# Causal attention with exact-split scores on one Trainium2 core: the mask of the second score pass done by penalty rows and a select on GpSimd instead of mask products on TensorE

**Trace summary.** How to read it: one execution, slowest core, us unless ns; L and a number is a source line. 1 busy time by engine, 2 the same in 40 slices (tenths; PEclk the granted TensorE clock), 3 DMA queues, 4 the chain that set the end, 5 groups by cost and what they waited for, 6 DMA issues and landing times.

```text
span 592.2 us, 12819 instructions
## 1 busy us (share of the span) xinstructions
PE 483.3 (82%) x3854; PEld 373.3 (63%) x3855; DVE 331.5 (56%) x912; ACT 294.1 (50%) x455; POOL 243.6 (41%) x323
## 2 busy tenths in 40 slices
PE   4689999999999963699999990699734999999930
PEld 2434545454555452699999990456534999899930
DVE  5676777777777358344444444525775444444422
ACT  3442555555555823466666650444314666666600
POOL 4451221212121205377777753000035577677622
PEclk9775999999999975699999995689755999999985
DMA  4544333333331201111121114000011112111234
GB/s 117 142 133 122 103 80 106 102 100 93 98 113 55 73 2 75 25 46 51 46 50 50 46 38 151 0 1 0 2 75 24 34 46 50 42 50 50 47 92 138
DMA packets 28099, 39.48 MB, mean 67 GB/s; under 512 B 7032, under 2 KB 18872, under 8 KB 27816
## 3 DMA queue, kind: packets, MB, share of 16 engines
q1 hardware_dynamic: 22704, 28.40, 16.3%
q0 software_dynamic: 5248, 10.75, 7.3%
q10 hardware_dynamic: 120, 0.00, 0.0%
HBM read 27.20 MB, written 11.53 MB: 65 GB/s over the span
## 4 chain that ended last, share of the span: by engine, by line
PE 65%; DVE 13%; issue 6%; DMA 5%; POOL 5%; ACT 4%; ACTq 0%; SPq 0%; POOLq 0%; DVEq 0%
PE PS L416 10%; PE PS L424 10%; PE PS L432 10%; PE PS L1155 7%; PE PS L1194 6%; PE PS L1178 6%; PE PS L1184 2%; DVE XW L198 2%; PE PS L1159 2%; DMA G<-xn_dram,gidx 2%; PE PS L663 2%; POOL y_dram L575 2%; DMA SCR<-y_dram 2%; DVE cmax L1328 2%; PE PS L407 1%
## 5 line engine op out<-in xcount | busy, mean ns | idle before, releaser
L1328 DVE TENSOR_REDUCE cmax<-PS 128x1 f32<-128x384 f32 (+3 forms) x176 | 110.7, 641 | 39.5 <-PE PS L1159 36.1
L1073 ACT ACTIVATE SCR<-PS 128x1024 f32<-128x1024 f32 (+1 forms) x96 | 81.6, 880 | 75.7 <-PE PS L1184 75.1
L524 DVE TENSOR_TENSOR hs<-hs,PS 128x512 f32<-128x512 f32 x78 | 53.6, 688 | 91.5 <-PE PS L424 91.5
L486 ACT ACTIVATE wcur<-WE 128x1024 f32 x78 | 82.6, 1058 | 44.2 <-PE PS L424 34.1
L575 POOL DMA_INDIRECT y_dram<-ytile,sidx x78 | 79.9, 1024 | 56.5 <-PE PS L407 32.8
L568 POOL DMA_INDIRECT G<-xn_dram,gidx x78 | 80.3, 1029 | 28.5 <-issue 23.2
L416 PE MATMUL PS<-xt,wcur 128*128 128x128 f32 x624 | 85.8, 282 | 0.0
L424 PE MATMUL PS<-xt,wcur 128*128 128x128 f32 x624 | 84.3, 279 | 0.0
L432 PE MATMUL PS<-WE,hs 128*128 x624 | 82.6, 275 | 1.3 <-DVE ytile L540 1.3
L416 PEld LDWEIGHTS PS<-xt,wcur 128*128 128x128 f32 x624 | 79.3, 199 | 0.0
L424 PEld LDWEIGHTS PS<-xt,wcur 128*128 128x128 f32 x624 | 78.2, 197 | 0.0
(11 more groups left out here) (171 smaller groups left out, 613.0 us busy)
## 6 DMA issues: line engine op xcount, KB each, us to landing
QA<-q_dram SPq DMA_DIRECT2D x16, 288.0 KB
KA<-k_dram SPq DMA_DIRECT2D x48, 96.0 KB
SCR<-y_dram SPq DMA_DIRECT2D x16, 256.0 KB, 5.0
xn_dram<-XW SPq DMA_DIRECT2D x2, 1088.0 KB, 4.0
WE<-wg SPq DMA_DIRECT2D x8, 256.0 KB, 2.7
WE<-wu SPq DMA_DIRECT2D x8, 256.0 KB, 2.8
WE<-wd SPq DMA_DIRECT2D x8, 256.0 KB, 2.9
k_dram<-WE SPq DMA_DIRECT2D x12, 128.0 KB
```

Source lines behind the costliest of these rows:

```text
L486: nc.scalar.activation(wcur[par][:, :], WGU[:, ds(off, 2 * HID)], ACT.Copy).then_inc(s["w"], 1)
L1073: nc.scalar.activation(PT[par][:, a0:a0 + na, SEG[kb]:SEG[kb] + n], src, ACT.Exp).then_inc(exp_done, 1)
L1328: nc.vector.reduce_max(cmax[hg % 2][:, a0:a0 + na, i], PS[:, (NM * hg + k) % 2, 0:na * n].rearrange("p (a n) -> p a n", a=na), AX.X).then_ ...
```

**Old kernel.**

- time, 3 runs: 596.01 us median (590.41 to 596.31)
- the profiled execution: 593.99 us, its span 592.2 us
- PE / DVE / ACT / POOL busy, share of the span: 82% / 56% / 50% / 41%
- chain that ended last, by engine: PE 65%; DVE 13%; issue 6%; DMA 5%; POOL 5%; ACT 4%
- DMA traffic: 39.48 MB, mean 67 GB/s

**Computes.**

```python
kqv = layernorm(x) @ W_kqv                      # (4, 512, 384)
k, q, v = split(kqv), each (4, 512, 16 heads, 8)
bias = m[head] * (key_position - query_position)
score = einsum('bqhd,bkhd->bhqk', q, k) / sqrt(128) + bias
score = where(key_position <= query_position, score, -inf)
attn = softmax(score, axis=-1)
x = x + einsum('bhqk,bkhd->bqhd', attn, v).reshape(4, 512, 128)
```

**Patch.** The second pass no longer has its 11 mask matmuls a unit. In their place the contraction of the second pass grows from 81 to 112 rows: 31 constant rows per side. Row r (0 to 30) of `QA` is -1e30 where the query lies before position 16(r+1) and 0 elsewhere, and row r of `KA` is 1 where the key lies at or behind that position; their product drives a score far down where the key lies in a later 16-wide block than the query. Inside such a 16x16 block nothing is masked ahead of the exponential; after it GpSimd writes zeros above the diagonal in the 128 x 4 x 128 diagonal block of `PT`, once per key block (4 selects a unit), and `values` waits for the select instead of the exponential. The constant rows are made on GpSimd before the attention and loaded by 8 DMAs into all `QA` and `KA`. The first pass keeps its mask matmuls. `place` and `BROWS` move into memory used by expert weights later, and the unit loops of GpSimd and VectorE are unrolled.

```diff
@@ -33,8 +33,11 @@
 NPART = 3
 PROD0 = 2 * NPART
 KROWS = PROD0 + NPART * NPART * HD
-MROWS = KROWS + NPART
-ONE0 = 64
+CUT = 16
+NCUT = S // CUT - 1
+MAX0 = KROWS + NCUT
+MROWS = MAX0 + NPART
+ONE0 = 96
 UC = GH * S
 NEG = -1.0e30
 EPS = 1e-5
@@ -104,7 +107,6 @@
         table_in = sb("table_in", [1, 1])
         table_out = sb("table_out", [1, 1])
         ident_b = sb("ident_b", [P, P], bf16)
-        mask_kq = sb("mask_kq", [P, P], bf16)
         mask_qk = sb("mask_qk", [P, P], bf16)
         WQK = sb("WQK", [P, 2 * D])
         WV = sb("WV", [P, D])
@@ -132,8 +134,9 @@
         row_slope = sb("row_slope", [BR, 2, NPART])
         row_add = sb("row_add", [BR, 2])
         row_mul = sb("row_mul", [BR, 2])
-        place = sb("place", [BR, S], i32)
-        BROWS = sb("BROWS", [BR, 2, S], bf16)
+        place = early[0:BR, 0:S].bitcast(i32)
+        CUTS = early[0:NCUT, 2 * S:3 * S].bitcast(bf16).rearrange("p (a n) -> p a n", a=2)
+        BROWS = early[0:BR, S:2 * S].bitcast(bf16).rearrange("p (a n) -> p a n", a=2)
         QA = [sb(f"QA{i}", [MROWS, UC], bf16) for i in range(HG)]
         KA = [sb(f"KA{i}", [MROWS, UC], bf16) for i in range(HG)]
         PT = [SCR[:, 10240 * i:10240 * (i + 1)].bitcast(f32).rearrange("p (a n) -> p a n", a=GH)
@@ -171,6 +174,8 @@
         qk_loaded = [sem(f"qk_loaded{i}") for i in range(HG)]
         max_ready, max_used, st_ready, exp_done = (
             sem("max_ready"), sem("max_used"), sem("st_ready"), sem("exp_done"))
+        cuts_ready, exp_masked = sem("cuts_ready"), sem("exp_masked")
+        cuts_loaded = [sem(f"cuts_loaded{i}") for i in range(HG)]
         cmax_transposed, negc_ready, cparts_ready = sem("cmax_transposed"), sem("negc_ready"), sem("cparts_ready")
         crows_loaded = [sem(f"crows_loaded{i}") for i in range(2)]
         vu_ready, pv_done, ot_ready, to_ready, normed, x_added = (
@@ -824,7 +829,7 @@
             def load_max(u, hg):
                 sp.wait_ge(cparts_ready, u + 1)
                 for i in range(NPART):
-                    sp.dma_start(QA[hg][KROWS + i:KROWS + i + 1, :].rearrange("o (k t) -> o k t", t=P),
+                    sp.dma_start(QA[hg][MAX0 + i:MAX0 + i + 1, :].rearrange("o (k t) -> o k t", t=P),
                                  cparts[hg % 2][:, i, :]).then_inc(crows_loaded[hg % 2], 16)
 
             def store_parts(g):
@@ -845,6 +850,11 @@
             sp.wait_ge(parts_stored[0], 96)
             for hg in range(HG):
                 load_operands(0, hg)
+            sp.wait_ge(cuts_ready, 2)
+            for hg in range(HG):
+                for side, A in enumerate((QA, KA)):
+                    sp.dma_start(A[hg][KROWS:MAX0, :].rearrange("r (a t) -> r a t", t=S),
+                                 CUTS[:, side, :].unsqueeze(1).to_broadcast([NCUT, GH, S])).then_inc(cuts_loaded[hg], 16)
             store_parts(1)
             load_max(0, 0)
             store_parts(2)
@@ -852,6 +862,9 @@
             load_max(1, 1)
             for g in range(1, B):
                 sp.wait_ge(parts_stored[g], 64)
+            for hg in range(HG):
+                sp.wait_ge(bias_loaded[hg], 32)
+                sp.wait_ge(cuts_loaded[hg], 32)
 
             for w, d in ((WQ2, wq2), (WK2, wk2)):
                 sp.dma_start(w[:, :, :], d.unsqueeze(1).to_broadcast([P, 2, K2])).then_inc(ld_small, 16)
@@ -939,6 +952,12 @@
                     nc.gpsimd.tensor_tensor(QKP[g][:, 2, a], QKR[g % 3][:, a], QKP[g][:, 1, a],
                                             ALU.subtract).then_inc(part3_pool, 1)
 
+            for side, value in enumerate((NEG, 1.0)):
+                link(nc.gpsimd.memset(CUTS[:, side, :], value))
+            nc.gpsimd.affine_select(out=CUTS[:, 0, :], in_=CUTS[:, 0, :], pattern=[[-1, S]], compare_op=ALU.is_ge,
+                                    fill=0.0, base=CUT - 1, channel_multiplier=CUT).then_inc(cuts_ready, 1)
+            nc.gpsimd.affine_select(out=CUTS[:, 1, :], in_=CUTS[:, 1, :], pattern=[[1, S]], compare_op=ALU.is_ge,
+                                    fill=0.0, base=-CUT, channel_multiplier=-CUT).then_inc(cuts_ready, 1)
             third_part(1)
             for i in range(2):
                 link(nc.gpsimd.memset(VU[i][:, :, :, :], 0.0))
@@ -979,10 +998,19 @@
                 xs = X[:, ds(b * BT, BT), 32 * hg:32 * hg + 32].rearrange("p t (a d) -> p t a d", a=GH)
                 nc.gpsimd.tensor_tensor(xs, xs, NRM[par][:, :, :, :], ALU.add).then_inc(x_added, 1)
 
+            def mask_weights(u, par, kb):
+
+                pool.wait_ge(exp_done, NX * u + GROUPS_OF_KB[kb] + 2)
+                diag = PT[par][:, :, SEG[kb]:SEG[kb] + P]
+                nc.gpsimd.affine_select(out=diag, in_=diag, pattern=[[0, GH], [1, P]], compare_op=ALU.is_ge, fill=0.0,
+                                        base=0, channel_multiplier=-1).then_inc(exp_masked, 1)
+
             def step(u, batch, hg, previous_batch, last=False):
                 if not last:
                     split_max(u + 1, (hg + 1) % 2)
                 unit_values(u, hg % 2, batch, hg)
+                for kb in range(BT):
+                    mask_weights(u, hg % 2, kb)
                 if previous_batch is not None:
                     add_unit(u - 1, (hg + 1) % 2, previous_batch, (hg + 3) % HG)
 
@@ -990,12 +1018,8 @@
             nc.gpsimd.memset(carrier[:, :], 0.0).then_inc(x_added, 2)
             pool.wait_ge(v_copied, B)
             split_max(0, 0)
-            step(0, 0, 0, None)
-            with pool.Fori(0, B - 1) as b:
-                for j in range(1, HG + 1):
-                    step(b * HG + j, b + j // HG, j % HG, b)
-            for u in range(U - 3, U):
-                step(u, B - 1, u % HG, B - 1, last=(u == U - 1))
+            for u in range(U):
+                step(u, u // HG, u % HG, (u - 1) // HG if u else None, last=(u == U - 1))
             add_unit(U - 1, 1, B - 1, HG - 1)
             pool.wait_ge(ld_const_rest, 16)
             for f in range(2):
@@ -1142,7 +1166,7 @@
                 project_values(g - 1)
                 project(g)
             project_values(B - 1)
-            pe.wait_ge(consts_cast, 2)
+            pe.wait_ge(consts_cast, 1)
 
             def max_bank(u, hg, k, index, first):
                 a0, na, i = MBANKS[k]
@@ -1156,8 +1180,8 @@
                                      KA[hg][0:KROWS, S * a:S * a + n], start=(a == a0), stop=False,
                                      skip_group_check=True)
                 diag = PS[:, bank, 0:na * n].rearrange("p (a n) -> p a n", a=na)[:, :, n - P:n]
-                nc.tensor.matmul(diag, ident_b[:, :], mask_qk[:, :].unsqueeze(1).to_broadcast([P, na, P]), start=False, stop=True,
-                                 skip_group_check=True).then_inc(max_ready, 1)
+                nc.tensor.matmul(diag, ident_b[:, :], mask_qk[:, :].unsqueeze(1).to_broadcast([P, na, P]), start=False,
+                                 stop=True, skip_group_check=True).then_inc(max_ready, 1)
 
             def transpose_max(u, par):
                 pe.wait_ge(max_used, NM * (u + 1))
@@ -1175,18 +1199,13 @@
                 for a in range(a0, a0 + na):
                     bank = 2 + 2 * (k % 2) + (a - a0) // per
                     c = (a - a0) % per * n
-                    nc.tensor.matmul(PS[:, bank, c:c + n], KA[hg][0:MROWS, S * a + P * kb:S * a + P * kb + P],
-                                     QA[hg][0:MROWS, S * a + P * kb:S * a + S], start=(c == 0), stop=False,
-                                     skip_group_check=True)
-                for bk in range(na // per):
-                    bank = 2 + 2 * (k % 2) + bk
-                    diag = PS[:, bank, 0:per * n].rearrange("p (a n) -> p a n", a=per)[:, :, 0:P]
-                    last = nc.tensor.matmul(diag, ident_b[:, :], mask_kq[:, :].unsqueeze(1).to_broadcast([P, per, P]), start=False, stop=True,
-                                            skip_group_check=True)
+                    last = nc.tensor.matmul(PS[:, bank, c:c + n], KA[hg][0:MROWS, S * a + P * kb:S * a + P * kb + P],
+                                            QA[hg][0:MROWS, S * a + P * kb:S * a + S], start=(c == 0),
+                                            stop=(a - a0) % per == per - 1, skip_group_check=True)
                 last.then_inc(st_ready, 1)
 
             def values(u, par, kb):
-                pe.wait_ge(exp_done, NX * u + GROUPS_OF_KB[kb] + 2)
+                pe.wait_ge(exp_masked, BT * u + kb + 1)
                 if kb == 0:
                     pe.wait_ge(vu_ready, u + 1)
                     pe.wait_ge(ot_ready, u + 1)
@@ -1256,6 +1275,8 @@
                     transpose_max(0, 0)
             for hg in range(2, HG):
                 pe.wait_ge(bias_loaded[hg], 32)
+            for hg in range(HG):
+                pe.wait_ge(cuts_loaded[hg], 32)
             step(0, 0, 0, first=True)
             with pe.Fori(0, B - 1) as b:
                 for j in range(1, HG + 1):
@@ -1317,7 +1338,6 @@
                     rest(1)
```

(7 more changed lines are left out.)

**Outcome.** Slower: a run takes 2.6% more time than it did.

The changed kernel takes 609.89 us (606.76 to 611.02, 4 runs) against 594.95 us (590.41 to 596.31, 4 runs) before: ratio 1.0256, 95% interval 1.0187 to 1.0325. The profiled execution has a span of 609.3 us where it was 592.2. It is slower, and outside the range that was given.

The account below looks back on a forecast made before the run. The prediction took TensorE to bound the kernel where the change acts. Its terms, 12.6 + 2 - 3 - 1 - 1, came to about 10 us off the profiled 594, giving 584.0 us, with 576 to 592 holding it 8 times in 10.

Parts of the forecast that it names:

- the setup term: Before the second pass: the constant rows and their eight loads fall into slack and cost up to 1 us.
- The mask matmuls: Second pass on TensorE: removing eleven, 8.9% of the chain, saves 0.90 us a unit, 12.6 us over about 14 units.
- The larger contraction: Second-pass matmuls: growing from 81 to 112 rows adds no columns, so nothing was counted for it.
- The waits that would surface: Shortened units: hidden TensorE waits, with reduces feeding back through two banks, cost 0.2 us a unit, about 3 us in all.
- the terms for the units: Attention units: 12.6 us saved at full clock, some 2 us more at half clock, about 3 us lost to waits.
- the start-up at half clock: First two units, at half clock: may give some 2 us more where they don't wait for the reduces.
- The select: GpSimd, four new a unit: at 1154 ns each, GpSimd works 7.0 us of 9.2 and stays off the path.
- the way to the slower side: GpSimd: a select of about 2.4 us makes it the bound at 12 us a unit, about 624 us; slower chance 0.12.
- The 1 us at the tail: End of attention: the last select, between the last exponential and last values product, costs about 1 us more.

**Why the prediction was wrong.**

**The main cause.** The kernel became slower because eight setup loads of constant rows, 31 rows and 124 KB each, went one after the other through a single DMA engine: 24 GB/s at a DMA share of 0.07, some 5.2 us each, 36.6 us to issue all. TensorE stood idle for 30.04 us until the last constant rows had landed. The sync engine stood in these issues, so the stores and the rows of the maximum behind them were late too; TensorE waited 1.32 us more for those rows, and the second score pass started at 82.18 us instead of 50.44. With 32 rows instead of 31 and nothing else changed, an issue took 0.61 us and the kernel 576.29 us, 2.6% less than before the change (ratio 0.9739, 0.9673 to 0.9804). With the loads alone added to the kernel before, it took 624.52 us against 592.31. The Trainium skill, page "DMA: Bandwidth & Descriptors", section "Why a DMA increments its semaphore by 16 and not by 1", says that a DMA runs on the largest number of engines up to 16 that divides the slowest dimension of both sides; by that rule 31 rows give 1 engine, 32 and 16 give 16, 15 gives 15. The traces agree for 31 and 32 rows: a share of 0.07 of 16 engines with 31 rows, and with 32 rows 1.07 between 35 and 40 us, where the kernel before, which has no such loads, had 0.45. For 16 and 15 rows the sign is the time alone: a load of 31 rows cut into these two took about 1.6 us to issue, and the kernel 579.51 us.

**The step that failed** was the setup term: the constant rows and their eight loads were put at up to 1 us because they come before the second pass, "where I see slack". There was slack of about 9 us. In the queue of the sync engine before the change nothing is issued between 33.9 and 43.2 us, when the rows of the maximum go out (L827):

```profile
31.40 0.42 SPq L832 DMA_DIRECT2D q_dram<-WE  x1
31.87 1.99 SPq L812 DMA_DIRECT2D k_dram<-WE  x3
43.16 1.87 SPq L827 DMA_DIRECT2D QA<-cparts  x3
```

But the loads were not sized at all. They took 36.6 us to issue and cost 31.7. At 0.61 us an issue they fit in the slack, as the kernel with 32 rows shows (second pass at 50.85 us), so the term would have been right for a load that spreads over the engines.

**The mask matmuls** were put at 0.90 us a unit by their share of the chain. Twelve units took 10.03 us less (110.12 against 120.15), which is 0.84 us a unit (the 10.13 us that the prediction took for a unit was one long one; the mean was 10.01): the mechanism was right and the size nearly so. The two loops unrolled alone gave nothing (593.37 against 592.31 us, ratio interval 0.9975 to 1.0063), and with the loads alone a unit kept its 10.0 us, so by elimination the gain lies with the second pass and its masks. The larger contraction cost no TensorE time that shows: the second-pass matmuls averaged 299 ns over 81 rows and 299 ns over 112.

**The waits that would surface** were put at 0.2 us a unit. At most 0.06 us did, the 0.90 us of the mask matmuls less the 0.84 that a unit gave. TensorE was busy 39.77 us of 40 after as before (39.73), though its weight loads waited 19.8 us in 90 for the reduces instead of 15.7; these waits stayed under matmuls still running. Between the first second-pass group and the end of the attention stage 14.84 us were gained, where the terms for the units summed to 12.6 + 2 - 3 = 11.6. Of the 3.2 us more, some 1.5 lie in the start-up at half clock (3.53 us gained up to the first output transposes, forecast 2), and 1.7 in the units behind it (11.31 us gained, forecast 12.6 - 3 = 9.6).

**The select** was priced by bound at up to 1154 ns, that of GpSimd's tensor operation with two inputs over 128x512. It took 633 ns. GpSimd worked 21.07 us of 40, half the time, so the way to the slower side that the prediction named, a select of 2.4 us that makes GpSimd the bound, did not occur; the time went up by another way. The Trainium skill, page "GPSIMD Engine Reference", section "Engine selection", puts two-input elementwise operations on GpSimd at about half VectorE's speed and one-input ones at roughly line rate; 1154 against 633 ns for the same number of elements fits that, though neither operation was run on VectorE here. The 1 us at the tail is not seen in the time. From 200 us on, weight loads of the values product did wait for selects three times, 1.1 us in all, but the chain there goes from the exponentials to the layernorm of earlier batches and not through a select, and from the start of the last two exponentials on the chain to the memset of the routing there were 15.0 us before (204.79 to 219.80) and 14.9 after (221.79 to 236.70).

**The sum.** As the marks of the trace have it: 31.74 us lost ahead of the second pass, 14.84 us gained within the attention, 16.9 us slower; the spans say 17.1. The gain of the change was under-forecast by some 3 us and sits in the kernel; loads of 31 rows on one DMA engine hid it: with 32 rows 16.0 us came off (592.31 to 576.29) where about 10 were forecast.

What stays open: how much would have been left of the loss if TensorE's wait for the constant rows or the order of the issues alone had been changed. It wasn't tried, since the row count removes both.

**What to carry to other kernels.**

Size every new DMA, also one of setup, by the number of DMA engines that it will run on and not by its bytes alone. Here the count of rows decided it: loads of 32 rows, or of 16 and 15, were fast, and loads of 31 rows were not. A row of padding is cheaper than a load on one engine (here one row that computes nothing turned a ratio of 1.0256 into 0.9739, about 31 us). Where a queue is in order, a slow transfer also delays whatever is issued behind it, so read the issue time of its lines: 5 us for an issue where its neighbours take 0.6 is the sign. Removing matmuls from a stage where TensorE is busy 99% paid almost in full here (0.84 of 0.90 us a unit), and the engines that feed it kept below it (VectorE 31 of 40 us, GpSimd 21).

**What the runs showed of the hardware that was not expected.**

- The issuing engine was held by the loads that ran on one DMA engine. The first of the eight issues took 0.76 us, the second 4.17, those behind it 5.0 to 5.4, as long as the transfers themselves; and the store behind them, which took 0.42 us before the change, took 4.97.
- One DMA engine moved 1 KB runs within SBUF at 24 to 25 GB/s; with 32 rows the queue moved 188 to 202 GB/s between 30 and 40 us, stores and operand loads included.
- A select of GpSimd over 128 x 4 x 128 float32 took 633 ns, and over 31 x 512 bfloat16 602 ns: nearly the same.
- With 32 rows the granted clock was back at full from 55 us on (0.73 between 50 and 55 us, 1.00 in the next 5), where before the change it was 0.50 until 60 us and 0.95 between 60 and 65. In both, TensorE had been busy about 4.6 of 5 us between 45 and 50 us. What made the difference wasn't tried. It goes with the shortest start of the attention: 15.11 us from the first second-pass group to the first output transposes, against 16.44 with 31 rows (clock 0.50 up to 85 us, 0.71 in the next 5, then 1.00) and 19.97 before the change.
